# A recurrent layer with 16 gated experts on eight cores: the beginning in a new order, one load for state and bias, another scale for the weights

### What does this kernel compute?

```python
def reference(x, W0, Wkv, bkv, eta, router_w, router_b, expert_w):
    xn = layernorm(x)                                  # x: (8, 1024, 256)
    v = xn @ Wkv[256:].T + bkv[256:]
    W = W0                                             # a scan over 1024 steps
    for t in range(1024):
        y[t] = xn[:, t] @ W.T
        W = W - eta * 2 / (8 * 256) * (y[t] - v[:, t]).T @ xn[:, t]
    probs = softmax(xn @ router_w.T + router_b)        # 16 experts
    gate = top 6 of probs, divided by their sum, 0 elsewhere
    out = sum over e of (xn @ expert_w[e]) * gate[:, e]
    return x + y * silu(out)
```

### What was edited?

State and bias come in one load that is issued after the second part of x (before: two loads after the third part). The scale of an expert's weights comes from the sum over partitions of the largest magnitude (before: from a sum of squares formed on ScalarE), in five small steps and not seven. GpSimd forms the scaled weights and ScalarE rounds them to the high part; before, VectorE did the latter. The lists of all engines ahead of the loop are new; the loop begins at `k = 4` and not 3, the experts of chunks 0 and 1 stand ahead of it on TensorE, and the fillers inside the loop are gone.

```diff
-FIRST_ITER = 3
+FIRST_ITER = 4
@@ sync
                 sp.dma_start(x_all[:, a:b, :], x_in[:, a:b, :]).then_inc(x_loaded[n], 16)
+                if n == 1:
+                    sp.dma_start(small[:], small_in).then_inc(small_loaded, 16)
                 if n == 2:
-                    sp.dma_start(bias_eta[:], bias_in.broadcast_to([P, VR + 1])).then_inc(small_loaded, 16)
-                    sp.dma_start(state_raw[:], state_in).then_inc(small_loaded, 16)
                     sp.dma_start(w_raw[:], expert_in).then_inc(w_loaded, 16)
@@ gpsimd
+            first_factor(3)
+            scaled_weights(0)
+            scaled_weights(1)
             low_part(4)
+            newton_step(3, 0)
             first_factor(4)
             low_part(5)
-            for i in range(NEWTON_STEPS):
-                newton_step(EARLY_NORMS, i)
+            low_weights(0)
+            low_weights(1)
...
@@ scalar
-            def weight_squares():
-                act.wait_ge(w_loaded, 16)
-                nc.scalar.activation(w_sq[:].rearrange("p h e c -> p (h e c)"),
-                                     w_raw[:].rearrange("p h e c -> p (h e c)"), ACT.Square).then_inc(w_squared, 1)
+            def high_weights(h):
+                act.wait_ge(w_scaled, h + 1)
+                nc.scalar.activation(w_hi[:, h].rearrange("p e c -> p (e c)"), w_wide[:, h].rearrange("p e c -> p (e c)"),
+                                     ACT.Copy).then_inc(w_high, 1)
@@ vector
-            def weight_norms():
-                dve.wait_ge(w_squared, 1)
-                nc.vector.tensor_reduce(sq_part[:], w_sq[:].rearrange("p h e c -> p e h c"), AX.XY,
-                                        ALU.add).then_inc(sq_ready, 1)
+            def largest_weights():
+                dve.wait_ge(w_loaded, 16)
+                nc.vector.tensor_reduce(largest[:], w_raw[:].rearrange("p h e c -> p e h c"), AX.XY, ALU.max,
+                                        apply_absolute_value=True).then_inc(largest_ready, 1)
...
-            def high_weights(h):
-                dve.wait_ge(scale_step, 7)
-                wide = w_scale[:].unsqueeze(2).broadcast_to([P, EXPERTS, COLS])
-                nc.vector.tensor_tensor(w_hi[:, h], w_raw[:, h], wide, ALU.mult).then_inc(w_high, 1)
...
+            statistics(2)
             guesses(0)
-            for m in range(EARLY_OPS):
-                newton_op(0, m)
+            scaled_masks()
+            newton_op(0, 0)
+            statistics(3)
+            newton_op(0, 1)
+            mean_and_variance(2)
+            newton_op(0, 2)
+            mean_and_variance(3)
+            newton_op(0, 3)
+            guesses(1)
...
@@ tensor
-            keep_warm(20)
+            keep_warm(21)
             transposes(0)
+            fill()
             transposes(1)
-            keep_warm(3)
+            fill()
...
             gram(0)
-            keep_warm(2)
+            memory_half(0, 0)
+            memory_half(0, 1)
...
             fourth_sum(3)
+            experts(0, 0)
+            experts(0, 1)
+            squares(4)
             errors(2)
             product4(3)
+            experts(0, 2)
...
             for k in range(FIRST_ITER, LAST_ITER):
                 def beside(n, k=k):
                     piece = AHEAD + n
                     j = k - EXPERT_LAG + piece // PIECES
-                    if j >= 0:
+                    if j >= E_BANKS:
                         experts(j, piece % PIECES)
-                    else:
-                        fill()
```

More of the change, by code:

```diff
@@ L274, in program @@
         out_ready = sem("out_ready")
+        state_raw = small[:, 0:HALVES * (COLS + VR)].rearrange("p (h c) -> p h c", h=HALVES)
+        bias_eta = small[:, HALVES * (COLS + VR):]
         state = state_vr[:, :, 0:COLS]
@@ L621, in _ @@
             turned_full(1)
-            weight_squares()
+            normalize(2)
+            normalize(3)
+            turned_high(2)
+            turned_full(2)
             act.wait_ge(zeros_ready, 5)
             squares_out(0)
-            normalize(2)
+            turned_high(3)
             turned_squares_out(0)
+            turned_full(3)
             squares_out(1)
@@ L648, in _ @@
             turned_high(4)
-            eighths_out(2)
             turned_full(4)
             turned_squares_out(3)
-            normalize(5)
+            error_out(1)
+            eighths_out(2)
+            normalize(6)
+            high_weights(0)
             fourths_out(3)
+            high_weights(1)
+            turned_high(5)
+            turned_full(5)
             error_out(2)
             product4_out(3)
-            turned_high(5)
-            normalize(6)
-            turned_full(5)
+            squares_out(4)
+            normalize(7)
             eighths_out(3)
-            squares_out(4)
             turned_squares_out(4)
-            normalize(7)
+            fourths_out(4)
+            error_out(3)
+            squares_out(5)
             turned_high(6)
+            product4_out(4)
             turned_full(6)
-            fourths_out(4)
+            eighths_out(4)
+            turned_squares_out(5)
+            turned_high(7)
+            turned_full(7)
+            normalize(8)
+            fourths_out(5)
             for k in range(FIRST_ITER, LAST_ITER):
@@ new lines, in _ @@
+            mean_and_variance(2)
[3 more added lines that the diff above has]
+            guesses(1)
+            newton_op(0, 4)
+            state_op(0)
+            newton_op(0, 5)
+            state_op(1)
+            newton_op(0, 6)
+            state_op(2)
+            newton_op(0, 7)
+            state_op(3)
+            newton_op(0, 8)
+            newton_op(1, 0)
+            scaled_deviations(0)
+            newton_op(1, 1)
+            state_op(4)
@@ L991, in _ @@
+            newton_op(1, 2)
+            statistics(4)
+            newton_op(1, 3)
+            mean_and_variance(4)
+            newton_op(1, 4)
+            statistics(5)
+            newton_op(1, 5)
+            mean_and_variance(5)
+            newton_op(1, 6)
+            statistics(6)
+            newton_op(1, 7)
             early_low()
[L992 to L995, removed]
+            newton_op(1, 8)
+            mean_and_variance(6)
@@ L996, in _ @@
+            scaled_deviations(1)
+            statistics(7)
             masked_gram(0)
-            for m in range(5, EARLY_OPS):
-                newton_op(1, m)
-            scaled_deviations(1)
+            residual(0)
+            mean_and_variance(7)
+            top_logits(0)
+            guesses(2)
             masked_gram(1)
[L1001 to L1004, removed]
+            largest_weights()
+            newton_op(2, 0)
@@ L1005, in _ @@
+            masked_gram(2)
             second_factor(0)
-            statistics(6)
-            statistics(7)
+            statistics(8)
+            statistics(9)
+            newton_op(2, 1)
             third_factor(0)
-            residual(0)
-            for j in range(4, 8):
-                mean_and_variance(j)
+            newton_op(2, 2)
+            masked_gram(3)
+            newton_op(2, 3)
             second_factor(1)
             fourth_factor(0)
-            masked_gram(2)
-            guesses(2)
@@ L1016, in _ @@
-            newton_op(2, 0)
-            third_factor(1)
-            newton_op(2, 1)
-            newton_op(2, 2)
+            newton_op(2, 4)
+            scale_op(0)
+            newton_op(2, 5)
+            scale_op(1)
+            newton_op(2, 6)
+            third_factor(1)
+            newton_op(2, 7)
+            scale_op(2)
+            newton_op(2, 8)
+            scale_op(3)
+            scaled_deviations(2)
+            scale_op(4)
             update(0)
-            newton_op(2, 3)
@@ L1022, in _ @@
             fourth_factor(1)
-            newton_op(2, 4)
-            newton_op(2, 5)
+            second_factor(2)
+            mean_and_variance(8)
+            mean_and_variance(9)
+            statistics(10)
             residual(1)
[L1026 to L1032, removed]
-            third_factor(2)
-            statistics(8)
+            mean_and_variance(10)
@@ L1035, in _ @@
+            top_logits(1)
+            third_factor(2)
+            statistics(11)
+            statistics(12)
+            mean_and_variance(11)
+            mean_and_variance(12)
+            statistics(13)
+            fourth_factor(2)
             update(1)
-            top_logits(1)
-            weight_norms()
-            fourth_factor(2)
+            guesses(3)
+            masked_gram(4)
             residual(2)
             second_factor(3)
-            statistics(9)
-            statistics(10)
+            top_logits(2)
@@ L1043, in _ @@
+            mean_and_variance(13)
+            statistics(14)
+            statistics(15)
             third_factor(3)
-            masked_gram(4)
+            mean_and_variance(14)
             update(2)
[L1046 to L1054, removed]
+            mean_and_variance(15)
@@ L1055, in _ @@
```

(96 more changed lines are left out.)

138 lines of the change are left out of this document (50 added, 88 removed).

### What does the profiler show before the change?

How to read it: one execution, slowest core, us unless ns; L and a number is a source line. 1 busy time by engine, 2 the same in 40 slices (tenths; PEclk the granted TensorE clock), 3 DMA queues, 4 the chain that set the end, 5 groups by cost and what they waited for, 6 DMA issues and landing times.

```text
span 278.6 us, 9502 instructions; the slowest of 8 cores (274.0 to 278.6 us)
## 1 busy us (share of the span) xinstructions
PE 261.7 (94%) x2849; PEld 255.3 (92%) x2849; DVE 230.6 (83%) x1094; ACT 151.6 (54%) x612; POOL 194.4 (70%) x488
## 2 busy tenths in 40 slices
PE   7598889999999999999999999999999999999880
PEld 7597788999999999999999999999999999999660
DVE  3567889999898989898989889898888687868874
ACT  1364664565656566665566666656575656554100
POOL 3111489869577986698777967798668866674684
PEclk9959999999999999999999999999999999999997
DMA  6599700000000000000000000000000000000000
GB/s 150 173 339 348 291 4 4 0 2 5 0 12 4 12 2 12 4 12 2 1 12 4 11 4 12 5 9 2 13 2 12 2 1 12 5 9 4 9 12 19
DMA packets 4369, 10.67 MB, mean 38 GB/s; under 512 B 864, under 2 KB 2912, under 8 KB 3424
## 3 DMA queue, kind: packets, MB, share of 16 engines
q1 hardware_dynamic: 4320, 10.07, 11.4%
HBM read 9.02 MB, written 1.05 MB: 36 GB/s over the span
## 4 chain that ended last, share of the span: by engine, by line
PE 82%; DVE 5%; POOL 4%; DMA 4%; issue 3%; ACT 1%; SPq 1%; POOLq 0%; DVEq 0%; ACTq 0%
PE e_bank L1281 27%; PE chain_bank L1247 8%; PE chain_bank L1261 6%; PE t_bank L1161 5%; PE factor_bank L1218 4%; PE power_bank L1210 4%; PE power_bank L1199 4%; PE factor_bank L1224 4%; DMA state_raw<-state_t 4%; PE chain_bank L1255 3%; PE eighth_bank L1232 3%; PE gram_bank L1187 3%; PE gram_bank L1190 2%; PE gram_bank L1188 2%; PE eighth_bank L1238 2%
## 5 line engine op out<-in xcount | busy, mean ns | idle before, releaser
L1281 PE MATMUL e_bank<-w_hi,xt_hi 128*128 128x256 f16 x256 | 67.2, 273 | 2.5 <-DVE prod L867 2.0
L1281 PE MATMUL e_bank<-w_hi,xt_lo 128*128 128x256 f16 x256 | 65.6, 273 | 0.0
L406 POOL TENSOR_TENSOR pair<-prod 128x256 f32<-128x256 f32 x64 | 46.5, 727 | 26.9 <-DVE prod L867 26.8
L1281 PE MATMUL e_bank<-w_lo,xt_hi 128*128 128x256 f16 x256 | 64.4, 273 | 0.1
L388 POOL TENSOR_TENSOR xt_lo<-xt,xt_hi 128x256 f16<-128x256 f32 x63 | 43.2, 685 | 15.1 <-ACT xt L566 13.5
L560 ACT ACTIVATE xt_hi<-t_bank 128x256 f16<-128x256 f32 x63 | 24.1, 383 | 45.6 <-PE t_bank L1161 45.6
L867 DVE TENSOR_TENSOR prod<-e_bank,gate 128x512 f32<-128x512 f32 x64 | 43.6, 682 | 0.3 <-issue 0.2
L1247 PE MATMUL chain_bank<-state_vr,xt 128*128 128x80 f32 x256 | 42.3, 262 | 0.3 <-DVE state_vr L858 0.3
L553 ACT ACTIVATE xs<-x_all,shift,root 128x256 f32<-128x256 f32 x64 | 38.0, 596 | 5.6 <-DVE shift L751 5.5
L1247 PEld LDWEIGHTS chain_bank<-state_vr,xt 128*128 128x128 f32 x256 | 38.4, 194 | 0.7 <-DVE state_vr L858 0.5
L1281 PEld LDWEIGHTS e_bank<-w_hi,xt_hi 128*128 128x128 f16 x256 | 33.0, 131 | 4.1 <-DVE prod L867 3.4
(11 more groups left out here) (131 smaller groups left out, 805.0 us busy)
## 6 DMA issues: line engine op xcount, KB each, us to landing
x_all<-x_rows SPq DMA_DIRECT2D x7, 1024.0 KB, 17.9
out_rows<-z_sum SPq DMA_DIRECT2D x15, 64.0 KB, 1.7
x_all<-x_rows SPq DMA_DIRECT2D x2, 256.0 KB, 3.2
x_all<-x_rows SPq DMA_DIRECT2D x1, 512.0 KB, 7.4
w_raw<-experts SPq DMA_DIRECT2D x1, 512.0 KB, 10.5
state_raw<-state_t SPq DMA_DIRECT2D x1, 80.0 KB, 9.8
out_rows<-z_sum SPq DMA_DIRECT2D x2, 32.0 KB, 1.5
bias_eta<-bias SPq DMA_DIRECT2D x1, 24.5 KB, 8.6
```

The lines of the kernel that those rows point to most:

```text
L406: nc.gpsimd.tensor_tensor(pair[:, j % 3].rearrange("p e c -> p (e c)"), prod[:, j % 3, 0:half].rearrange("p e c -> p (e c)"), prod[:, j % ...
L1281: ins = nc.tensor.matmul(bank[:, own, :], x, w[:, own, :], start=(piece == 0), stop=(piece == PIECES - 1), skip_group_check=True)
```

### How long did it take before?

| what | value |
|---|---|
| median of 3 runs (lowest to highest) | 278.57 us (277.98 to 279.62) |
| the profiled execution's own time | 280.38 us |
| its span, slowest core (core 2) | 278.6 us |
| spans of all cores | 274.0 to 278.6 us |
| TensorE busy | 261.7 us, 94% |
| VectorE busy | 230.6 us, 83% |
| ScalarE busy | 151.6 us, 54% |
| GpSimd busy | 194.4 us, 70% |
| HBM read | 9.02 MB |

### Did it help?

Faster: a run takes 1.6% less time than it did.

The kernel after takes 274.35 us (median of 4, 273.52 to 275.26) against 278.63 us before in the same comparison: 4.28 us less, ratio 0.984 with a 95% interval of 0.9814 to 0.9866. It is faster, by 1.6% and clear of noise; the forecast was 271.4 us with a range of 268 to 275.5. In four of the executions that the experiments rest on some cores ran far longer than the others (294.76, 314.02, 316.35 and 1426.02 us): the ratios leave these out, the medians of the table do not, and of the last one, whose trace is that of the kernel "after, late load", only cores 0 to 5, with spans of 273.1 to 275.8 us, are read.

A forecast was written before the change was run, and what follows sets the result against it. Bound by order and arrival, not yet TensorE: the slowest core waits for state and bias. 278.6 - 4.6 (slow cores reach core 3's course) - 2.6 (net, beyond it) = 271.4 us, range 268 to 275.5.

The forecast's parts named there:

- the place in the queue: Load of state and bias queues behind 1 MB of x, landing at 12.46 us; the change puts it ahead of 512 KB.
- Late cores follow the punctual one once the load comes in time: Beginning of the kernel: with the small load early, the slow cores come to core 3's course, 4.6 us sooner.
- That term: Beginning of the kernel: bringing the slow cores to core 3's course by the earlier load saves 4.6 us.
- Beyond core 3's course another 2.6 us net: Fewer fillers, experts in gaps and work moved off VectorE and ScalarE, less a later first normalization: 2.6 us net saved.
- 20 filler products taken off TensorE in the loop: Main loop: 20 fillers leave and experts of chunks 0 and 1 fill gaps; at 0.125 us each, up to 2.5 us.
- Taking the high parts of the weights off VectorE and the squares off ScalarE: Weight work: two wide VectorE multiplications go to ScalarE and ScalarE's squaring disappears; no separate size given.
- The first normalization comes about 1 us later: Beginning: statistics and masks interleaved with the first Newton steps delay the first normalization by about 1 us, by estimate.
- The way to the other side, TensorE waiting in order behind weight work: Lists put weight work before the recurrence; TensorE idles, loses clock: 4.7 us back, some 2 us stalls, about 281; slower 0.07.

The follow-up runs named there:

- after, late load: The kernel after with the one load of state and bias issued behind the third part of x again, lists unchanged: 277.90 us, ratio 0.9944.

### Why was the prediction right or wrong?

**The main cause of the measured 4.3 us.** Two things add up. By ratios to the kernel before the gain is 4.5 us. Joining the two loads of state and bias into one and issuing it early, alone in the old order, took 2.0 us of it (276.83 us, ratio 0.9929): late cores came to the course of the punctual ones. The new order of the lists with the rest of the change took the other 2.5 us (ratio 0.984). The largest part of the order's gain that was isolated is the place of chunk 3: with only its transposes, Gram product, masking and squaring moved back, the kernel took 276.45 us, ratio 0.9896, so 1.6 us of the gain were gone, by ratios whose intervals just touch. The steps of the recurrence show where the time went. Each chunk has one residual, formed on VectorE, and the next chunk's follows from it. On core 3 the three steps from residual 1 to residual 4 shrank from 15.3 to 10.1 us, though the first masked Gram matrix came 1.7 us later and the next step grew from 4.3 to 5.5 us. With chunk 3 late these three steps took 11.8 us on core 4, which gives back 1.7 of the 5.2 us; where in the new lists the rest comes from stays open. Fewer fillers were not tried alone. In the chain of waits on core 3, 20 filler products took 2.2 us of the three steps before, and 19 products, 15 of them experts, 2.1 us after, so a smaller number of such products is not what shortened them.

**Which half of the load's change gives the 2.0 us is not shown.** One load of 104.5 KB issued late, at 2.15 us behind the whole first 1 MB of x, landed by 9.2 us on each of the 14 cores read of two kernels. The second of two late loads landed at 11.5 to 12.5 us on four of eight cores in the kernel before. The old list asks for the data from 9.5 us on, so by this estimate joining the loads could have been enough without moving them; that kernel was not run. The prediction reasoned from the place in the queue alone.

**Late cores follow the punctual one once the load comes in time: right.** The spans with the one early load alone were 273.9 to 274.9 us in the profiled execution, where they had been 274.0 to 278.6, and no core had a stretch at a low granted clock between 10 and 20 us. Before, core 2's TensorE idled 2.8 us of five, at a granted clock of 0.79, and was then granted 0.53 for five. The Trainium skill, page "TensorE: Matmul & The Clock Gate", section "What's actually happening", says that "the default state is throttled, and activity releases the throttle"; the trace agrees, with 0.53 after the idling and 1.00 from 20 us on.

**That term is worth 4.6 us: wrong, it was 2.0.** This is the step that failed. The prediction subtracted core 3 from core 2 of one profiled execution (278.6 - 274.0). That execution took 280.38 us, more than any of the timed ones that the median of 278.57 comes from (277.98 to 279.62). In seven other executions of the kernel before the slowest core spanned 276.3 to 278.4 us, median 277.1. And with the one early load the slowest of eight cores spans 274.9 to 275.4 us, median 275.1, and not the 274.0 of the single best one. So 277.1 - 275.1 = 2.0 us. The sum also began from a span, 278.6 us, and gave its result as a time, although that execution's own time was 280.38 us; from there the same sum would have ended at 273.2 us. It went unseen because the median time, 278.57 us, happens to equal that span. The forecast drop was 7.2 us and the measured one 4.3; the measured time lies in the upper part of the range.

**Beyond core 3's course another 2.6 us net: its size came out (2.5 us), its reasons did not, and so the size is luck.** The prediction priced 20 filler products taken off TensorE in the loop at 0.125 us each, 2.5 us. But moving the 24 expert products of chunks 0 and 1 from the beginning back into the loop changed the ratio from 0.984 to 0.9846, 0.2 us: on core 3 the steps of iterations 5 and 6 take 3.65 us without any expert product and 3.75 with them, and ahead of the loop TensorE waits 1.0 us of five once the products are gone. The price of a product was taken where TensorE is full and applied where another engine ends the step. Taking the high parts of the weights off VectorE and the squares off ScalarE gave 0.3 us in the old order, within the noise. What counted was not in the sum: the order of the lists in which the first chunks are prepared, of which the early place of chunk 3 is the part shown.

**The first normalization comes about 1 us later: right in direction, too small.** Core 3 normalizes chunk 0 at 8.91 us and not at 7.33, 1.6 us later. On core 6 of the kernel after the load landed at 7.8 us (1.70 + 6.10), VectorE waited 1.6 us for it ahead of the first Newton step, and its first masking came at 13.81 us. So the load's arrival is still on the path of the slowest core, since the new list puts the masks first. With the masks first and the one load late the kernel loses 2.9 us, ratio 0.9944. With the masks later in the list and the one load late it has the lowest median measured, 273.14 us, ratio 0.9799; against 0.984 the intervals still overlap at their edges.

**The way to the other side, TensorE waiting in order behind weight work: not in the kernel after, and in small beside it.** GpSimd's 2.27 us for the low parts of the weights stood ahead of Newton steps for chunk 8; its transposes stood ahead of the error product of chunk 4; and the step from residual 4 to 5 took 5.5 us. In the kernel after expert products filled TensorE's time up to these transposes. With the experts moved into the loop TensorE waited 0.90 us there, and the step still took 5.5 us. With the Newton steps moved ahead of the weights as well it took 4.8 us, and the kernel 0.75 us less by ratios (0.9846 to 0.9819), a difference that the intervals do not make certain. The clock did not fall in that stretch.

The Trainium skill, page "DMA: Bandwidth & Descriptors", section "Queues, rings and completion order", says that each DMA engine takes up a ring's descriptors in their order. The trace agrees as far as it can: the one load of 104.5 KB took 3.4 to 6.1 us to land behind 512 KB of x on the eight cores of the kernel after, and 6.1 to 7.0 us behind 1 MB in the two kernels that issue it late. What stands ahead is not all: the 80 KB of the state, as the second of two loads behind the same 1 MB, took 5.8 to 9.8 us.

### What carries over to other kernels?

Take the size of a spread between cores from the slowest core of several executions and not from two cores of one profile, and keep spans and times apart in a sum. In a beginning where engines wait for each other, do not price an instruction that is taken away by its duration; look which operation each step of the recurrence waited for, and try that one earlier for the chunks that come first. When an edit joins two loads and moves them too, run each half alone before the gain is put down to the place. A load that is put ahead moves another one back, so its best place depends on the first wait in the consumer's list: try load and list together.

### What did the runs show of the hardware?

The same load lands at different times on eight cores that issue it alike. In the kernel before four cores waited for state and bias until 11.5 to 12.5 us, while the other four had them by the time they came to the masks, at 9.7 to 10.9 us; in the kernel after, with one load issued earlier, one core waited until 7.8 us and another went ahead at 5.6. One load issued late landed within 0.9 us of the same time on the 14 cores read (6.1 to 7.0 us after its issue), the second of two late ones within 4.0 (5.8 to 9.8). The granted clock goes by core too: in the kernel with the masks later in VectorE's list and the load early, the core whose TensorE idled 2.0 us between 10 and 15 us was granted 0.87 there and 0.79 in the next five, and ended at 273.7 us; the seven others of that execution ended at 271.1 to 272.0. One of these seven idled 2.3 us in the same stretch and was granted 1.00 throughout, so the idle time of the stretch alone does not tell which core dips. The time is that of the slowest of the eight.
